# Self and cross attention of different batches in shared units of sixteen heads, with a step order of its own for each engine

### Which function is being tuned?

```python
def _self_attn(h, ...):                       # one window of 128 tokens
    scores = einsum('bnqhd,bnkhd->bnhqk', q, k) / sqrt(D)
    attn = softmax(scores); o = attn @ v
    return o @ w_so + b_so
def _topk_cross_attn(h, ctx, ...):
    scores = einsum('bqhd,bkhd->bhqk', q, k) / sqrt(D)
    top_s, top_i = top_k(scores, 16)
    o = softmax(top_s) @ v[top_i]
    return o @ w_co + b_co
h = _ln(x) * (1 + sc_msa) + sh_msa;  x = x + _self_attn(h) * g_msa
h = _ln(x) * (1 + sc_mca) + sh_mca;  x = x + _topk_cross_attn(h, ctx) * g_mca
h = _ln(x) * (1 + sc_mlp) + sh_mlp;  x = x + _swiglu(h) * g_mlp
# second layer on x: evidence attention, router, 3 experts, gate
```

### What was edited?

Attention now goes batch by batch. Unit u covers sixteen heads: eight of self attention of batch u//2 and eight of cross attention of batch u//2-2, each on two of the four row groups. A unit has four quarters of four heads, two of each stage. The scores of a unit fill all of `score` (four banks) and wait until all exponentials of the unit before are done; transposed probabilities go to bank 4, four heads at a time. The q, k, v, projection, normalisation and modulation steps take one batch of each stage at a time. x is kept in three group tiles, and the transposed context goes through device memory to stage B. The first segment has attention alone for batch steps -1 to 6 (the last of these in part); then come 15 segments with stage B beside four batch steps of A; then stage B alone. Each engine has an order of steps of its own in the mixed segments (`PLAN`).

```diff
-UNITS = 2 * G
-BESIDE = [1, 1, 0, 1, 0, 0, 2, 1, 0, 2, 1, 0, 2, 1, 0, 1, 2, 0, 3, 1, 0, 2, 1, 0, 0, 1, 3, 1, 0, 1, 0, 0, 1, 2,
...
+QUARTERS = 4
+SELF, CROSS = 0, 1
+PARTS = {"project": (-1, -3), "residual": (-1, -3), "stats": (-1, 1), "norm": (-1, 1), "turn_x": (-1, 1),
+         "turn_ctx": (-1,), "q2k2": (-1,), "q1k1": (1,), "v": (-1, 1)}
+def stage_at(u, g):
+    return SELF if g // 2 == u % 2 else CROSS
+def batch_of(u, stage):
+    return u // 2 - 2 * stage
...
+def first_segment(n):
+    i = G + 2
+    steps = [s for d in range(-1, i) for s in time_steps(d)] + time_steps(i)[:CUT]
+    return [s for s in steps if valid(s, n)]
...
+PLAN = {
+    "pe": """
+        q2k2.6 turn.53 mlp_a.0 mlp_b.0 mlp_a.1 mlp_b.1 v.6 q1k1.6 mlp_a.2 mlp_b.2 scores.14 turn.54 mlp_a.3
...
+    "dve": """
+        mlp_b.0 mlp_b.1 soft.55 mlp_b.2 soft.56 pick.55 soft.57 v.6 mlp_b.3 invert.13 soft.58 mlp_b.4 mlp_b.5
...
-            def scores(k):
-
-                b, half, before = k % UNITS // 2, k % 2, 2 * UNITS * now[0]
-                if before + k >= 2:
-                    pe.wait_ge(R["copied"], before + k - 1)
+            def scores(u):
+
+                if u:
+                    pe.wait_ge(R["exped"], max(soft_at[k] for k in softs(u - 1)) + 1)
...
                 for c in range(KC):
-                    for g in range(2):
-                        r = slice(32 * (2 * half + g), 32 * (2 * half + g) + 32)
-                        last = mm(score[:, k % 2, 4 * g + 2 * c:4 * g + 2 * c + 2, :].rearrange("p e n -> p (e n)"),
-                                  qT[r, c, b * P:(b + 1) * P],
-                                  kM[r, c, b, :, :].rearrange("p e n -> p (e n)"), start=True, stop=True)
+                    for g in range(QUARTERS):
+                        s = stage_at(u, g)
+                        if s not in stages_of(u, B):
+                            continue
+                        r, slot = slice(32 * g, 32 * g + 32), batch_of(u, s) % 2
+                        last = mm(score[:, g, 2 * c:2 * c + 2, :].rearrange("p e n -> p (e n)"),
+                                  qT[s][r, c, slot, :], kM[s][r, c, slot, :, :].rearrange("p e n -> p (e n)"),
+                                  start=True, stop=True)
                 last.then_inc(R["scored"], 1)
...
-                for j in range(8):
-                    last = nc.tensor.transpose(score[:, k % 2, j, :], prob[:, k % 2, j, :], ident[:, :])
-                last.then_inc(R["turned"], 1)
+                ps, f = fill_a("turn", k)
+                for j in range(4):
+                    last = nc.tensor.transpose(ps[:, j * P:(j + 1) * P], prob[:, quarter_of(k), j, :], ident[:, :])
+                last.then_inc(f, 1)
...
+                elif name == "q1k1":
+                    has(use_a("turn_x", k))
+                    ps, f = fill_a(name, k)
+                    for m in range(2 * KC):
+                        last = product_into(ps[:, m * P:(m + 1) * P],
+                                            [(w_qkv[:, kk, m * P:(m + 1) * P], hT[:, 1, kk, :]) for kk in range(KC)])
+                    last.then_inc(f, 1)
```

More of the change, by code:

```diff
@@ L82 @@
[L82 to L90, removed]
@@ new lines, in quarter_of, with valid @@
+def quarter_of(k):
+    u, o = divmod(k, QUARTERS)
+    return 2 * (u % 2 if o < 2 else 1 - u % 2) + o % 2
+def valid(step, n):
+    name, k = step
+    if name in PARTS:
+        return bool(parts(name, k, n))
+    if name in ("soft", "pick", "turn"):
+        return k >= 0 and k % QUARTERS // 2 in stages_of(k // QUARTERS, n)
+    return k >= 0 and bool(stages_of(k, n))
+SCALE = {"soft": 8, "pick": 8, "turn": 8, "values": 2, "output": 2, "invert": 2, "scores": 2}
+TIME = (
+    ("soft", 0), ("turn", -1), ("soft", 1), ("soft", 2), ("values", -1), ("output", -1), ("pick", 2),
+    ("turn", 0), ("project", 0), ("soft", 3), ("turn", 1), ("pick", 3), ("residual", 0), ("turn", 2),
+    ("turn_ctx", 0), ("turn", 3), ("stats", 0), ("invert", 0), ("scores", 1), ("soft", 4), ("norm", 0),
+    ("soft", 5), ("turn_x", 0), ("soft", 6), ("values", 0), ("output", 0), ("pick", 6), ("turn", 4),
+    ("q2k2", 0), ("q1k1", 0), ("soft", 7), ("pick", 7), ("invert", 1), ("v", 0), ("turn", 5), ("scores", 2),
+    ("turn", 6),
+)
@@ new lines, with segment, all_steps @@
+IS_B = {name for name, _ in STAGE_B}
+def segment(g, n, engine):
+    out = []
+    for word in PLAN[engine].split():
+        name, k = word.split(".")
+        if name in IS_B:
+            out.append(("B", (name, int(k))))
+        else:
+            step = (name, int(k) + SCALE.get(name, 1) * G * g)
+            out += [("A", step)] * valid(step, n)
+    return out
+def all_steps(n, engine):
+    out, f = [[]], 0
+    for step in first_segment(n):
+        out[0].append(("A", step))
+        if step[0] == "soft" and f < len(FOLDS):
+            out[0].append(("fold", FOLDS[f]))
+            f += 1
+    assert f == len(FOLDS)
+    out[0] += [("B", s) for s in NEXT]
+    for g in range(n // G - 1):
+        out.append(segment(g, n, engine))
+    return out + [[("B", s) for s in STAGE_B if s not in NEXT]]
@@ new lines, in round_of, with bank_of, a_uses @@
+def round_of(r, stage, step):
+    return r + 1 if stage == "B" and step in NEXT else r
+BANK_OF = {"turn0": 4, "turn1": 4, "turn2": 4, "turn3": 4, "values": 5, "project": 5, "turn_x": 4, "turn_ctx":
+           5, "q2k2": 5, "q1k1": 4, "v": 5}
+def bank_of(name, k):
+    return BANK_OF.get(name + str(k % QUARTERS) if name == "turn" else name)
+def a_uses(segments):
+    count, out = {4: 0, 5: 0}, {}
+    for seg in segments:
+        for stage, step in seg:
+            b = bank_of(*step) if stage == "A" else None
+            if b:
+                out[step] = (b, count[b])
+                count[b] += 1
@@ L143, in two, with fills_of, b_uses @@
     return [(n, i) for n in names for i in range(2)]
[L146 to L173, removed]
+def fills_of(name, k):
+    if name in ("turn_b",):
+        return two(f"x{k}")
+    if name in ("mlp_a", "mlp_b"):
+        return [(name[-1], k)]
+    if name == "mlp_down":
+        return [("down", k // 4)] if k % 4 == 0 else []
+    if name in ("query", "match", "weights", "evidence"):
+        return [(name, k)]
+    if name in ("router", "router_turn"):
+        return [("router", int(name == "router_turn"))]
+    if name == "expert_x":
+        return [("expert", k)]
+    if name in ("mix0", "mix1"):
+        return [("mix", 2 * k + int(name[-1]))]
+    return []
+def b_uses(segments):
+    out, i = {}, 0
+    for r, seg in enumerate(segments):
+        for stage, step in seg:
+            if stage == "B":
+                for name in fills_of(*step):
+                    out[(round_of(r, stage, step), *name)] = (6 + i % 2, i // 2)
+                    i += 1
+    return out
 def slot_of(h):
@@ L346, in program, with use_a, softs, gates_loaded @@
         now = [0]
[L348 to L352, removed]
-        def use_b(name, i, r=None):
[L356 to L367, removed]
+        segments = {engine: all_steps(B, engine) for engine in PLAN}
+        a_use = a_uses(segments["pe"])
+        soft_at = {}
+        for seg in segments["dve"]:
+            for stage, step in seg:
+                if stage == "A" and step[0] == "soft":
+                    soft_at[step[1]] = len(soft_at)
+        cross_at = {k: i for i, k in enumerate(k for k in soft_at if k % QUARTERS >= 2)}
+        def use_a(name, k):
+            return a_use[name, k]
+        b_use = b_uses(segments["pe"])
+        def use_b(name, i, r=None):
+            return b_use[now[0] if r is None else r, name, i]
+        def softs(u):
+            return [k for k in range(QUARTERS * u, QUARTERS * u + QUARTERS) if k in soft_at]
+        def gates_loaded(i):
+            return 16 * sum(len(parts("project", j, B)) for j in range(i % 2, i + 1, 2))
+        def x_tile(b):
+            return x_of[b // G % 3][:, b % G, :]
+        def rows_of(u, stage):
+            half = u % 2 if stage == SELF else 1 - u % 2
+            return slice(64 * half, 64 * half + 64)
         x_d = t["x"].rearrange("(n g) l c -> n l g c", g=G)
         ctx_d = t["ctx_1024"].rearrange("(n g) l c -> n l g c", g=G)
+        ctxT_d = nc.dram_tensor("ctxT_kept", [NG, P, KC, T], F32).ap()
         out_d = out.rearrange("(n g) l c -> n g l c", g=G)
@@ L488, in round_ @@
-                if with_b:
-                    for b in range(G):
-                        sp.wait_ge(R["summed"], G * (r - 1) + b + 1)
-                        sp.dma_start(out_d[r - 1, b], mix[:, b, :]).then_inc(s_out, 16)
-                if r + 1 < NG:
-                    after(use_a("y2", 1))
-                    load_gate(0, r + 1)
+                for stage, (name, k) in segments["sp"][r]:
+                    if stage == "A" and name == "stats":
+                        if k + 2 <= B + 2:
+                            load_gates(k + 2)
+                        if 4 <= k + 3 < B:
+                            load_x(k + 3)
```

(205 more changed lines are left out.)

634 lines of the change are left out of this document (309 added, 325 removed).

### What did one profiled run look like?

How to read it: one execution, slowest core, us unless ns; L and a number is a source line. 1 busy time by engine, 2 the same in 40 slices (tenths; PEclk the granted TensorE clock), 3 DMA queues, 4 the chain that set the end, 5 groups by cost and what they waited for, 6 DMA issues and landing times.

```text
span 3565.0 us, 55532 instructions
## 1 busy us (share of the span) xinstructions
PE 3362.9 (94%) x17868; PEld 2114.7 (59%) x17868; DVE 2418.3 (68%) x11464; ACT 1864.7 (52%) x5692; POOL 167.5 (5%) x272
## 2 busy tenths in 40 slices
PE   6779999999999999999999999999999999999979
PEld 4446665666656566665656666566666656666545
DVE  1575948668595876849577585867759486685932
ACT  3445555554555555465555545555455555545523
POOL 0000000000000000000000000000000000000000
PEclk7889999999999999999999999999999999999989
DMA  6001000010000101000010100001010000100000
GB/s 213 30 7 36 6 14 30 13 36 13 31 10 10 36 13 36 13 19 20 11 36 13 36 7 23 20 13 36 13 36 6 14 30 13 36 13 17 12 3 6
DMA packets 76256, 87.53 MB, mean 25 GB/s; under 512 B 13330, under 2 KB 68478, under 8 KB 75454
## 3 DMA queue, kind: packets, MB, share of 16 engines
q1 hardware_dynamic: 75966, 83.99, 7.0%
HBM read 58.61 MB, written 8.59 MB: 19 GB/s over the span
## 4 chain that ended last, share of the span: by engine, by line
PE 77%; DVE 15%; ACT 4%; issue 2%; SPq 2%; POOL 0%; DVEq 0%; POOLq 0%; ACTq 0%
PE bank L906 22%; PE bank L836 13%; PE bank L850 6%; PE bank L736 6%; PE score L687 6%; PE score L699 5%; PE bank L758 3%; PE bank L771 3%; PE bank L921 3%; PE bank L721 3%; DVE left L1235 3%; DVE left L1245 3%; DVE prob L1255 2%; DVE top L1232 2%; DVE top L1242 2%
## 5 line engine op out<-in xcount | busy, mean ns | idle before, releaser
L1033 ACT ACTIVATE prob<-score,neg_max 128x128 f32<-128x128 f32 x2048 | 654.3, 374 | 573.9 <-DVE neg_max L1238 506.3
L836 PE MATMUL bank<-hB,w_m 128*128 128x512 f32 x1024 | 472.1, 600 | 11.3 <-ACT hB L1017 9.7
L921 PE MATMUL bank<-w_e,hidden 128*128 128x256 f32 x1536 | 370.0, 388 | 31.7 <-DVE xnb L1406 31.7
L906 PE MATMUL bank<-hB,w_e 128*128 128x512 f32 x768 | 364.1, 596 | 0.0
L1048 ACT ACTIVATE probT<-score 128x1024 f32<-128x1024 f32 x256 | 262.7, 1026 | 192.5 <-PE score L699 192.5
L906 PE MATMUL bank<-xnb,w_e 128*128 128x512 f32 x768 | 362.5, 594 | 0.0
L1128 ACT ACTIVATE z<-bank,vectors 128x128 f32<-128x128 f32 x896 | 257.0, 380 | 172.6 <-PE bank L906 171.2
L1220 DVE TENSOR_REDUCE rowmax<-score 128x4 f32<-128x512 f32 x256 | 173.8, 679 | 230.7 <-PE score L687 229.3
L921 PEld LDWEIGHTS bank<-w_e,hidden 128*128 128x128 f32 x1536 | 282.0, 194 | 80.1 <-DVE xnb L1406 37.5
L699 PEld LDWEIGHTS score<-ident,prob 128*128 128x128 f32 x2048 | 240.0, 142 | 131.0 <-issue 68.8
L699 PE MATMUL score<-ident,prob 128*128 128x128 f32 x2048 | 271.8, 277 | 42.1 <-DVE prob L1255 39.8
(11 more groups left out here) (194 smaller groups left out, 4852.6 us busy)
## 6 DMA issues: line engine op xcount, KB each, us to landing
gate_of<-gates SPq DMA_DIRECT2D x48, 512.0 KB, 3.8
x_in<-in_x SPq DMA_DIRECT2D x16, 512.0 KB, 5.0
ctx_a<-in_ctx SPq DMA_DIRECT2D x16, 512.0 KB, 3.8
ctx_b<-ctx_a SPq DMA_DIRECT2D x16, 512.0 KB, 2.9
ctxT_b<-ctxT_a SPq DMA_DIRECT2D x16, 512.0 KB, 3.6
out<-xnb SPq DMA_DIRECT2D x64, 128.0 KB, 1.7
w_ada<-in_L_xcond_w_ada SPq DMA_DIRECT2D x1, 2304.0 KB, 8.4
w_m<-in_L_xcond_w_m SPq DMA_DIRECT2D x1, 2048.0 KB, 13.4
```

Of the source, the lines that this page charges most:

```text
L836: last = mm(ps[:, :], w_m1[:, kk, c0:c0 + P], hB[:, kk, :], start=kk == 0, stop=kk == KC - 1)
L906: last = mm(bank[b][:, :], w[:, k0 + kk, c0:c0 + P], source[:, kk, :], start=k0 + kk == 0, stop=k0 + kk == 2 * KC - 1)
L921: mm(o, hidden[:, j, k * P:(k + 1) * P], w, start=j == chunks[0], stop=False)
L1033: last = f_(prob[:, k % 2, j, :], score[:, k % 2, j, :], ACT.Exp, scale=float(D) ** -0.5, bias=neg_max[:, k % 2, j:j + 1], **kw)
```

### How long did it take before?

| | |
|---|---|
| median of 3 runs | 3574.18 us (3568.3 to 3576.51) |
| profiled execution: time, span | 3566.8 us, 3565.0 us |
| mean granted TensorE clock | 0.979 |
| TensorE busy | 3362.9 us, 94% |
| TensorE weight loads busy | 2114.7 us, 59% |
| VectorE busy | 2418.3 us, 68% |
| ScalarE busy | 1864.7 us, 52% |
| score matmuls (L687), 2048 records | busy 296.3 us, one lasts 404 ns |
| chain that ended last | TensorE 77%, VectorE 15%, ScalarE 4% |

### What was predicted before the run?

The prediction took TensorE to set the pace of the steady part. From 3574 us it took off 103 for the scores and added 20 for narrow products and 30 for the ends: about 3520 us, range 3440 to 3590.

### Faster or slower?

The edit saved 4.8% of the run time.

The changed kernel takes 3403.05 us (median of 4 runs, 3401.33 to 3405.42) against 3573.87 us: a ratio of 0.9523, with a 95% interval of 0.9511 to 0.9534, or 171 us less.

A forecast was written before the change was run, and what follows sets the result against it.

The forecast's parts named there:

- TensorE as the bound: Steady part: TensorE busy 203.74 of 210 us, so time falls only by what leaves it and rises by what stalls it.
- The saving on the scores: Score matmuls on TensorE: sixteen records take 1.2 to 1.4 us in place of 2.12, saving about 90 to 115 us.
- Waits: TensorE's idle time, 6 us in 210: step orders may add or remove waits, not much can be won; counted as nothing.
- The strongest way to the other side: Score banks refilled only after all earlier exponentials; fixed orders stall TensorE 8 us a round, 120 us, about 3640 us; slower: 0.16.
- The cost of narrow products: q and k products on TensorE, moving 128 columns at a time instead of 512: about 20 us more.
- The ends: Stretch with attention alone covers six and a half batch steps instead of four batches: 30 us more in all.

### Why was the prediction right in direction and too small in size?

**Main cause.** The scores of attention contract over 32 partitions only. Before, a burst of them used two of TensorE's four row groups; now one burst covers sixteen heads on all four, and takes the same time: 1.08 us for sixteen records against 1.06 us for eight. There are 132 bursts in place of 256, and the scores' busy time over the run is 152.1 us instead of 296.3 us. In the fourteen equal rounds that make up the 171 us, the scores gave back 122 us and less idle time on TensorE 53 us. When full-width matmuls were put between the two pairs of row groups in 114 of the units, with all else as in the changed kernel, the time rose from 3403.05 to 3585.05 us, slightly above the 3574 us of the kernel before. So without the overlap nothing of the gain is left.

**TensorE as the bound: right.** It was said that TensorE sets the pace of the steady part, so only what leaves it or stalls it counts. The fourteen equal rounds gave 171.4 us, while VectorE and ScalarE got busier.

**The saving on the scores: the mechanism right, the size too small.** The prediction took 103 us, from weight loads that follow each other at 0.077 us and so 1.2 to 1.4 us for a burst. This step failed. Sixteen weight loads took 0.74 us, no longer than the eight of before (0.73 us), because loads for other row groups start 7 ns apart. What sets the burst is the chain of four records on each row group, which start 0, 320, 536 and 752 ns after the first, with the records of the other groups 7 ns apart beside them. So four groups cost hardly more than two: the scores' busy time fell by 144.2 us, or by 137 us where each record is counted only up to the start of the next. The Trainium skill, "TensorE: Matmul & The Clock Gate", Part 3, states a measured gain of 3.07 times for four row tiles of 32 rows with 512 columns. The trace agrees in size: eight full-width records of 256 columns take 1.73 us (1721.44 to 1723.17 us), so sixteen 3.46 us, which is 3.2 times the burst of 1.08 us.

A burst also has edges, which a count of records leaves out: in the kernel with the pairs apart an extra burst cost 1.4 us of busy time, not 1.06.

**Waits: put at nothing, and that failed too.** The prediction said that of some 6 us of idle time in 210 not much could be won. In the fourteen rounds idle time fell from 91.1 to 38.0 us, 3.8 us a round. The largest part is one wait of over 2 us in each round, of products with the experts' hidden values for VectorE: 30.4 us before, nothing now. In eight of these rounds the clock was 0.50 after this wait, and in one of them eight records took 3.50 us instead of 1.73; those products take 14 us less now. The strongest way to the other side had 120 us more from the refilling of all four banks of scores, which must wait for every exponential of the unit before; that wait costs TensorE 0.9 us over the whole run. But the danger from the orders was real: with one merged list for all engines the same units took 3805.07 us, and with only ScalarE moved a few places off its own order 3687.64 us. The engines' own orders do not bring the whole gain by themselves: with them in place and the overlap taken away the kernel is back at 3585.05 us. Both are needed.

**The cost of narrow products: about right, and one cost missed.** For q and k 20 us were forecast. Counted up to the start of the next record, these products took 17 us more in the fourteen rounds and 26 us more over the run. Transposing the probabilities four heads at a time instead of eight was not counted at all; it took 12 us more in the rounds and 16 us more over the run. The busy times of these two groups rose by 45 us each, but most of that is overlap with their neighbours and delays nothing.

**The ends: about right for the start, the rest not foreseen.** The forecast was 30 us more. The start grew by 38.1 us, but the last mixed round fell by 29.3 us, as the attention done early is missing there, and the end by 2.9 us: 5.9 us more in all.

**What stays open.** With the pairs of row groups apart the idle time of fourteen rounds was 66.0 us, against 38.0 us with the overlap and 91.1 us before; the wait of the experts' products was gone there too. So about half of the idle time won goes with the overlap. How the other 25 us divide between the own orders and the batch by batch steps was not settled, nor why the other matmuls took 11 us less in the rounds. A shared order tuned for these units was not tried. The Trainium skill, "TensorEngine Tiling (Array Packing)", Gotcha 1, says that different row tiles write to different PSUM banks; the changed kernel does so, with a bank for each quarter, and no run here shows what eight heads on four row groups in two banks would do.

### What carries over to other kernels?

Where a matmul contracts over 32 partitions, count bursts and not records: here a burst lasted as long as the chain on one row group, so filling all four row groups cost 0.02 us more than filling two, and where full-width matmuls met a burst there was an edge of some 0.3 us. To price a piece of work on the bounding engine, count it up to the start of the next record; the busy time of a group that is cut into smaller bursts grows without delaying anything. Before crediting a rewrite's new order or buffers, take away the one overlap on the bounding engine, and look in the trace whether the edit really took it away. With the bounding engine 98 to 99% busy in its steady part, moving steps of the other engines by a few places cost this kernel 285 to 465 us.

### What did the runs show of the hardware that was not expected?

Score matmuls for a row group that is free do not wait behind program-earlier matmuls for busy row groups: issued pair by pair, the second pair started 27 ns after the first, and the burst took 1.09 us against 1.08 us. The records do not name their row group; the reading rests on the starts and on the length of the burst. The Trainium skill, "TensorE: Matmul & The Clock Gate", Part 3, says that matmuls start and end in program order; read in this way, the starts differ from that, and the measurement decides.

With VectorE and ScalarE in one shared order the granted clock of the whole run was 0.959 against 0.981, and TensorE's busy time was 118 us longer for the same work (3360.3 against 3241.9 us), so waits on TensorE cost more than their own length. In one place TensorE waited 2.51 us for ScalarE, the clock was then 0.50 (343 to 345 us), and eight records of 256 columns took 3.32 us (342.40 to 345.72 us) instead of 1.73 us. By the mean clocks 159 us of the one run and 65 us of the other are lost to the lower level, an estimate from spans of 3867.6 and 3399.5 us; so at most 94 of the 118 us come from the clock.
